# Six-layer windowed attention inside a fused kernel: unpadded queries, 64x32 score parts, a shorter norm, another order of instructions

## What was changed

Four edits, all in the windowed block. (1) The queries are kept without the zeros, in `qt`: one copy of 128 partitions instead of two of 64; the memsets of `qd` go. Each score matmul of 128 rows and 64 stationary columns becomes two of 64 rows and 32 columns, one for each head of the pair. (2) The matmuls with the values write their output through a strided view, so that it stands in token order, and the copy to `ot` is one instruction instead of two. (3) The lower bound of the squared norm (`tensor_scalar` with max on 128x8) goes; the logarithm gets a bias of 1e-35 and the upper bound of 1/norm is the first operation of a `scalar_tensor_tensor` that replaces the `tensor_tensor`. (4) `WINDOW_BEATS` has other numbers, so the instructions of each engine come in another order.

```diff
--- before.py
+++ after.py
@@ -161,6 +161,7 @@
 
     sb = lambda n, s: ctx.enter_context(nc.sbuf_tensor(n, s, F32))
     g.ident, g.mean_of, g.centred, g.eps = sb("ident", [128, 128]), sb("mean_of", [128, 128]), sb("centred", [128, 128]), sb("eps", [128, 1])
+    g.tiny = sb("tiny", [128, 1])
     g.x_all, g.y_all = sb("x_all", [128, TOK]), sb("y_all", [128, TOK])
 
 
@@ -595,6 +596,7 @@
         def _(e):
             e.memset(g.eps[:, :], EPS).then_inc(eps_set, 1)
             e.memset(start[:, 128:256], 0.0).then_inc(start_set, 1)
+            e.memset(g.tiny[:, :], 1e-35)
             e.memset(half[:, :], -0.5).then_inc(half_set, 1)
             g.window_state.clear(e)
             by_beat(s.on_gpsimd(e) for s in streams)
@@ -619,11 +621,11 @@
 
 
 WINDOW_BEATS = {
-    "period": 56.6, "lag": 19.1, "part": 2.62, "qk": 4.18, "square": 0.47, "ss": 1.67, "rnorm": 2.31, "hat": 3.3,
-    "cos": 3.93, "sin": 4.35, "rot": 5.33, "turn": 6.67, "turned": 6.92, "values": -0.04, "next_values": 2.67, "v_copy": 1.25, "unit0": 11.59,
-    "unit1": 14.97, "unit2": 21.35, "unit3": 26.33, "max": 1.52, "exp": 3.11, "sum": 4.24, "norm": 4.77, "p_turn": 6.4, "p_copy": 7.06,
-    "av": 8.89, "o_copy": 9.64, "out0": 33.35, "out1": 37.67, "ffn": 40.41, "centre": 0.45, "y1": -7.16, "ln_square": 1.38, "var": 4.63,
-    "rstd": 4.86, "ln_norm": 6.53, "up": 7.3, "gelu": 8.26, "gated": 9.29, "down": 10.11, "y2": 14.65, "table": -19.49, "move": 12.21,
+    "period": 53.78, "lag": 19.52, "part": 2.52, "qk": 4.37, "square": 0.62, "ss": 1.92, "rnorm": 2.86, "hat": 3.02, "cos": 4.66,
+    "sin": 6.3, "rot": 7.03, "turn": 7.11, "turned": 8.46, "values": 2.25, "next_values": 2.85, "v_copy": 1.8, "unit0": 11.95,
+    "unit1": 16.52, "unit2": 21.23, "unit3": 25.83, "max": 1.95, "exp": 2.99, "sum": 3.64, "norm": 5.61, "p_turn": 5.98, "p_copy": 7.57,
+    "av": 8.53, "o_copy": 10.4, "out0": 32.51, "out1": 37.73, "ffn": 39.82, "centre": 0.48, "y1": -8.38, "ln_square": 2.91, "var": 2.84,
+    "rstd": 6.12, "ln_norm": 6.77, "up": 7.48, "gelu": 10.11, "gated": 9.46, "down": 9.61, "y2": 13.93, "table": 2.33, "move": -26.19,
 }
 
 
@@ -656,7 +658,7 @@
         self.base, self.wmask = sb("base", [128, 4, CH, DH]), sb("wmask", [128, CH, 128])
 
         self.wmask16, self.ident16 = sb("wmask16", [128, CH, 4, 128], BF16), sb("ident16", [128, 128], BF16)
-        self.qd, self.kt = ([sb(f"{n}_{z}", s) for z in range(SEQ)] for n, s in (("qd", [128, 2, HP // 2, 4, 2 * WIN]), ("kt", [128, HP, WIN + T])))
+        self.qt, self.kt = ([sb(f"{n}_{z}", s) for z in range(SEQ)] for n, s in (("qt", [128, 2, HP // 2, 128]), ("kt", [128, HP, WIN + T])))
         self.vs, self.pt = ([sb(f"{n}_{z}", s) for z in range(SEQ)] for n, s in (("vs", [128, CH, INNER]), ("pt", [128, 2, HP // 2, 2, 2, 64])))
         self.loaded = loaded
 
@@ -673,7 +675,6 @@
     def clear_others(self, e):
 
         for z in range(SEQ):
-            e.memset(self.qd[z][:, :, :, :, :], 0.0)
             e.memset(self.pt[z][:, :, :, :, :, :], 0.0)
 
     def masks(self, e, g):
@@ -718,11 +719,11 @@
                 flat = work[:, :, :].rearrange("p a (h t) -> p (a h) t", t=T)
                 self.ge, self.h, self.xn, self.lnb = flat[:, 0:3, :], flat[:, 4:7, :], flat[:, 8, :], flat[:, 9:11, :]
                 self.ss, self.rn = sb("ss", [128, 2, 8]), sb("rn", [128, 2, 8])
-                self.qd, self.kt, self.vs, self.pt = state.qd[z], state.kt[z], state.vs[z], state.pt[z]
+                self.qt, self.kt, self.vs, self.pt = state.qt[z], state.kt[z], state.vs[z], state.pt[z]
                 self.v = sb("v", [128, CH, INNER])
                 self.pr, self.mx, self.den = sb("pr", [128, 2, 8, 64]), sb("mx", [128, 2, 8]), sb("den", [128, 2, 8])
                 self.y1, self.xs = sb("y1", [128, T]), sb("xs", [128, T])
-                self.qk, self.squared, self.ssum, self.ss_max = done("qk", PARTS), done("squared", PARTS), done("ssum", PARTS), done("ss_max", PARTS)
+                self.qk, self.squared, self.ssum = done("qk", PARTS), done("squared", PARTS), done("ssum", PARTS)
                 self.log, self.rnorm, self.hatted = done("log", PARTS), done("rnorm", PARTS), done("hatted", PARTS)
                 self.cos_part, self.sin_part = done("cos_part", PARTS), done("sin_part", PARTS)
                 self.rotated = [done("rot_q", PARTS // 2), done("rot_k", PARTS // 2)]
@@ -790,8 +791,10 @@
                     hp = 4 * x + y
                     for a in range(4):
                         c0 = 128 * y + 64 * (a // 2)
-                        m = e.matmul(bank[64 * (a % 2):64 * (a % 2) + 64, c0:c0 + 64], self.qd[:, u % 2, y, a, :],
-                                     self.kt[:, hp, 128 * t + 32 * a:128 * t + 32 * a + 64], start=False, stop=y == 3 and a >= 2)
+                        for p in range(2):
+                            r, o = slice(64 * p, 64 * p + 64), 64 * (a % 2) + 32 * p
+                            m = e.matmul(bank[o:o + 32, c0:c0 + 64], self.qt[r, u % 2, y, 32 * a:32 * a + 32],
+                                         self.kt[r, hp, 128 * t + 32 * a:128 * t + 32 * a + 64], start=False, stop=y == 3 and a >= 2)
                 m.then_inc(self.score.sem, 1)
                 yield self.beat(l, UNIT[u] + B["p_turn"])
                 e.wait_ge(*self.norm.of(l, u))
@@ -810,7 +813,8 @@
                     for a1 in range(2):
                         for p in range(2):
                             h0 = 128 * (4 * x + y) + 64 * p
-                            m = e.matmul(self.B[3][64 * p:64 * p + 64, 128 * y + 64 * a1:128 * y + 64 * a1 + 64], (self.vs, self.v)[a1][:, t, h0:h0 + 64],
+                            o = self.B[3][64 * p:64 * p + 64, 128 * y:128 * y + 128].rearrange("p (b a q) -> p a b q", a=2, b=2)[:, a1, :, :]
+                            m = e.matmul(o, (self.vs, self.v)[a1][:, t, h0:h0 + 64],
                                          self.pt[:, u % 2, y, a1, :, 32 * p:32 * p + 32], start=True, stop=True)
                 m.then_inc(self.av.sem, 1)
 
@@ -857,8 +861,8 @@
                 e.activation(self.sq[:, n % 2, :], self.B[n % 2][:, :], ACT.Square).then_inc(self.squared.sem, 1)
                 yield self.beat(l, PART[n] + B["rnorm"])
                 rn = self.rn[:, n % 2, :]
-                e.wait_ge(*self.ss_max.of(l, n))
-                e.activation(rn, self.ss[:, n % 2, :], ACT.Ln).then_inc(self.log.sem, 1)
+                e.wait_ge(*self.ssum.of(l, n))
+                e.activation(rn, self.ss[:, n % 2, :], ACT.Ln, bias=g.tiny[:, :]).then_inc(self.log.sem, 1)
                 e.wait_ge(*self.log.of(l, n))
                 e.activation(rn, rn, ACT.Exp, scale=-0.5).then_inc(self.rnorm.sem, 1)
                 yield self.beat(l, PART[n] + B["turned"])
@@ -866,10 +870,7 @@
                 if j == 0:
                     if t:
                         e.wait_ge(*self.score.of(l, x))
-                    for p in range(2):
-                        r = slice(64 * p, 64 * p + 64)
-                        a = e.activation(self.qd[r, x, :, :, 32 * p:32 * p + 32],
-                                         self.B[2][r, :].rearrange("p (h a q) -> p h a q", h=4, a=4), ACT.Copy)
+                    a = e.activation(self.qt[:, x, :, :], self.B[2][:, :].rearrange("p (h q) -> p h q", h=4), ACT.Copy)
                 else:
                     a = e.activation(self.kt[:, 4 * x:4 * x + 4, WIN + 128 * t:WIN + 128 * t + 128], self.B[2][:, :].rearrange("p (h q) -> p h q", h=4), ACT.Copy)
                 a.then_inc(self.turned.sem, 1)
@@ -898,10 +899,7 @@
                 a.then_inc(self.p_copied.sem, 1)
                 yield self.beat(l, UNIT[u] + B["o_copy"])
                 e.wait_ge(*self.av.of(l, u))
-                for a1 in range(2):
-                    a = e.activation(self.ot[:, 4 * x:4 * x + 4, 128 * t:128 * t + 128].rearrange("p h (b a q) -> p h b a q", a=2, b=2)[:, :, :, a1, :],
-                                     self.B[3][:, :].rearrange("p (h a b q) -> p h a b q", h=4, a=2, b=2)[:, :, a1, :, :], ACT.Copy)
-                a.then_inc(self.o_copied.sem, 1)
+                e.activation(self.ot[:, 4 * x:4 * x + 4, 128 * t:128 * t + 128], self.B[3][:, :].rearrange("p (h q) -> p h q", h=4), ACT.Copy).then_inc(self.o_copied.sem, 1)
 
             def feed_forward_on_scalar(self, e, l):
                 cols = w.cols[:, l % 2, :]
@@ -935,14 +933,13 @@
                 if n >= 2:
                     e.wait_ge(*self.log.of(l, n - 2))
                 e.tensor_reduce(ss, self.sq[:, n % 2, :].rearrange("p (h d) -> p h d", h=8), AX.X, ALU.add).then_inc(self.ssum.sem, 1)
-                e.wait_ge(*self.ssum.of(l, n))
-                e.tensor_scalar(ss, ss, 1e-24, None, ALU.max).then_inc(self.ss_max.sem, 1)
                 yield self.beat(l, PART[n] + B["hat"])
                 e.wait_ge(*self.rnorm.of(l, n))
                 if n >= 2:
                     e.wait_ge(*self.sin_part.of(l, n - 2))
                     e.wait_ge(*self.cos_part.of(l, n - 2))
```

(3 more changed lines are left out.)

## The program it belongs to

```python
def l2norm(t):
    return t / jnp.maximum(jnp.linalg.norm(t, axis=-1, keepdims=True), 1e-12)

def attn_layer(x, Wqkv, qs, ksc, Wo):
    q, k, v = jnp.split(x @ Wqkv, 3, -1)             # 16 heads of 64
    q = l2norm(q) * qs
    k = l2norm(k) * ksc
    q = q * cos * scale + rotate_half(q) * sin * scale
    k = k * cos / scale + rotate_half(k) * sin / scale
    # 32 queries of a window against 64 keys: its own window and the one before
    sim = jnp.einsum('bhwie,bhwje->bhwij', bq, bk2) * QK_SCALE
    attn = jax.nn.softmax(jnp.where(mask, -big, sim), -1)
    return jnp.einsum('bhwij,bhwje->bhwie', attn, bv2).reshape(b, n, 1024) @ Wo

for i in range(6):
    x = attn_layer(shift_tokens(x), Wqkv[i], q_scale[i], k_scale[i], Wo[i]) + x
    x = ffn_layer(shift_tokens(x), ln_g[i], ln_b[i], W1[i], b1[i], W2[i], b2[i]) + x
```

## The kernel as it stood

| what | value |
|---|---|
| median of 3 runs | 902.31 us (902.02 to 903.15) |
| the profiled execution | 902.83 us |
| span of its slowest core (core 3) | 901.1 us |
| spans of the eight cores | 894.8 to 901.1 us |
| mean granted TensorE clock, by core | 0.920 to 0.937 |
| busy share: PE, PEld, DVE, ACT, POOL | 82%, 56%, 75%, 60%, 47% |
| the six layers of windowed attention | from about 62 to about 582 us of the span |

### Its profile

One profiled execution on the slowest core, in us unless ns is written; L12 is line 12 of the kernel. 1 busy time (PEld: TensorE's weight loads), 2 busy tenths in 40 slices (PEclk: granted clock), 3 DMA queues, 4 the chain that ended last, 5 costly groups with the idle time before them and its releaser, 6 DMA issues. The chain is left out here.

```text
span 901.1 us, 16857 instructions; the slowest of 8 cores (894.8 to 901.1 us)
## 1 busy us (share of the span) xinstructions
PE 736.4 (82%) x6229; PEld 505.6 (56%) x6229; DVE 673.1 (75%) x1360; ACT 544.9 (60%) x1270; POOL 426.1 (47%) x432
## 2 busy tenths in 40 slices
PE   6877888898988888897989898678885868698883
PEld 4844565566556655664566466456674656144461
DVE  3648986997789589959886988235699647889545
ACT  3326866687667777667766687436662637256532
POOL 1716764674476357726772675030897081700000
PEclk9899999999999999999999999969896888589997
DMA  8211100320131013101500110020201001100000
GB/s 244 88 32 42 43 2 18 107 85 1 42 124 42 2 41 126 43 1 42 166 2 1 41 43 2 5 90 0 77 1 32 16 4 52 36 7 2 1 1 12
DMA packets 18594, 38.67 MB, mean 43 GB/s; under 512 B 6216, under 2 KB 12360, under 8 KB 16464
## 3 DMA queue, kind: packets, MB, share of 16 engines
q1 hardware_dynamic: 18512, 37.59, 14.2%
HBM read 24.21 MB, written 0.26 MB: 27 GB/s over the span
## 5 line engine op out<-in xcount | busy, mean ns | idle before, releaser
L1018 POOL TENSOR_TENSOR wb_work<-wb_work,wb_tab 128x256 f32<-128x256 f32 x192 | 171.4, 913 | 113.1 <-DVE wb_work L945 112.6
L761 PE MATMUL bank<-wb_w_qkv,wb_ysh 128*128 128x512 f32 x192 | 106.1, 642 | 1.5 <-DVE wb_work L945 0.9
L1029 POOL TENSOR_TENSOR wb_pr<-wb_pr,wb_den 128x512 f32<-128x512 f32 x48 | 55.9, 1165 | 85.9 <-DVE wb_den L974 85.9
L767 PE MATMUL bank<-ident,wb_work 128*128 128x128 f32 x384 | 60.6, 282 | 23.6 <-POOL wb_work L1023 13.5
L945 DVE TENSOR_TENSOR wb_work<-bank,wb_rn 128x512 f32<-128x512 f32 x96 | 65.9, 686 | 16.5 <-ACT wb_rn L863 16.5
L937 DVE TENSOR_REDUCE wb_ss<-wb_work 128x8 f32<-128x512 f32 x96 | 65.0, 678 | 17.6 <-ACT wb_work L857 17.5
L952 DVE TENSOR_TENSOR wb_work<-wb_work,wb_tab 128x512 f32<-128x512 f32 x96 | 73.0, 761 | 1.7 <-issue 0.2
L767 PEld LDWEIGHTS bank<-ident,wb_work 128*128 128x128 f32 x384 | 42.7, 141 | 52.5 <-POOL wb_work L1023 25.0
L857 ACT ACTIVATE wb_work<-bank 128x512 f32<-128x512 f32 x96 | 56.5, 590 | 24.2 <-PE bank L761 23.2
L1023 POOL TENSOR_TENSOR wb_work<-wb_work 128x512 f32<-128x512 f32 x48 | 64.1, 1335 | 9.8 <-DVE wb_work L952 3.8
L780 PE MATMUL bank<-wb_w_qkv,wb_ysh 128*128 128x512 f32 x96 | 54.9, 656 | 15.5 <-DVE wb_ysh L999 9.6
(11 more groups left out here) (478 smaller groups left out, 1852.4 us busy)
## 6 DMA issues: line engine op xcount, KB each, us to landing
wb_w_qkv<-in_L_ffn_Wqkv SPq DMA_DIRECT2D x6, 1536.0 KB, 8.5
wb_vs<-wb_v SPq DMA_DIRECT2D x12, 768.0 KB, 5.2
wb_w_o<-in_wb_wo SPq DMA_DIRECT2D x6, 512.0 KB, 9.2
wb_w<-in_L_ffn_W SPq DMA_DIRECT2D x6, 341.0 KB, 9.4
wb_vs<-wb_v SPq DMA_DIRECT2D x12, 128.0 KB, 5.3
wb_w<-in_wb_w SPq DMA_DIRECT2D x6, 192.0 KB, 9.2
sk_operands<-sk_PQ SPq DMA_DIRECT2D x2, 512.0 KB, 5.3
wb_scales<-in_wb_scales SPq DMA_DIRECT2D x6, 128.0 KB, 4.4
```

What stands on the lines that cost most here:

```text
L761: e.matmul(self.B[n % 2][:, :], self.ysh[:, 128 * t:128 * t + 128], w.w_qkv[:, l % 2, f:f + 512], start=True, stop=True).then_inc(self.qk. ...
L767: m = e.transpose(self.B[2][:, 128 * y:128 * y + 128], self.ra[:, n % 2, 2 * y:2 * y + 2, :].rearrange("p a b -> p (a b)"), g.ident[:, :])
L1018: a = e.tensor_tensor(rb[:, :, o:o + 32], hat[:, :, s:s + 32], tab[:, l % 2, 2 * j + 1, t:t + 1, o:o + 32].to_broadcast([128, 8, 32]), ALU ...
```

## Measured

Run time went down by 5.3%.

| | before | changed |
|---|---|---|
| median | 902.71 us (902.02 to 903.22, 8 runs) | 854.44 us (854.12 to 855.81, 8 runs) |
| ratio, 95% interval | | 0.9467 (0.9457 to 0.9478) |
| span of the slowest core | 901.1 us | 853.0 us |
| end of the six layers in that span | 582.3 us | 534.8 us |

The kernel became 48.3 us faster, and the stage 47.5 us shorter: nearly all of it lies in the six layers. The busy time by engine over that stretch answers to the earlier trace rows; the columns are the same.

What follows compares the result with a forecast made beforehand. It took TensorE and VectorE together, with short chains between them, to bound the six layers. 25 us from VectorE plus 10 from ScalarE, less 16 of PE, gave about 20 us faster: 882 us, range 858 to 922.

Steps and rivals of the forecast that it cites:

- the new order was counted as neutral: The changed order of each engine's instructions in the six layers was expected to neither gain nor lose time.
- The charge for the scores: On TensorE, doubled score instructions might cost 0.65 us more a unit, 31 us in all; half was taken, 16 us.
- The alternative that the prediction named: On TensorE, four column groups run together, so 64-column score instructions go at about 18 ns and cost nothing.
- its strongest way to the slower side: Row halves share one bank, taking turns at 64 ns; 4.1 us a unit, about 940 us; slower overall had 0.28.
- The shares of the two engines: Half of the 50 us off VectorE comes through, 25 us, and a third of ScalarE's 30 us, 10 us.
- A small error in the path: The max and the doubled query copy were said to sit in the chain from a projection to its transpose.
- The sum for the edits: 35 us gained from work off VectorE and ScalarE, less 16 us of PE for scores: about 20 us faster.
- the forecast busy time: Query copies were to lose half of 57 us, leaving 48 of 599 ns, 29 us; output copies some 2 us.

## Afterwards

### Why the prediction was wrong

The prediction said 882 us with a range of 858 to 922, and faster; measured were 854.4 us. The direction was right, the gain of 48.3 us more than twice the 20 forecast.

**The main cause of the outcome.** The new order of instructions and the single query copy made the gain together. With the norm edit taken back the kernel took 858.7 us, so 44 of the 48 us are there without it. The new order alone, put into the old kernel, gave 22 us (880.65 us). The three edits of the work alone, in the old order, gave 20.5 us (881.99 us). In the new order the second query copy costs 27.0 us when it is put back (881.5 us); in the old order the query edit and the output edit together were worth 4.9 us (886.9 us with the norm edit alone, 882.0 us with all three).

**The step that failed: the new order was counted as neutral.** It was worth 22 us with no work removed, and 27.6 us on top of the edits (882.0 to 854.4). Most of the 22 us overlaps with what the norm edit does. With the padded queries left in, the norm edit alone gave 15.7 us, the new order alone 22, and both together, with the output edit, again 22 (880.9 us). The trace shows how. The 128x8 max on VectorE, which works from SBUF to SBUF, took a median of 663 ns in the old order and 173 ns in the new one, 52.3 and 32.5 us in all. In the old order 71 of the 96 took more than 200 ns, and each of these ended 0.03 us after a GpSimd instruction ended; in the new order it was 45 of the 96. Three of them, and GpSimd's instructions beside them, in the kernel before:

```profile
251.01 0.67 DVE L939 TENSOR_SCALAR wb_ss<-wb_ss 128x8 f32<-128x8 f32 x1
...
255.92 0.17 DVE L939 TENSOR_SCALAR wb_ss<-wb_ss 128x8 f32<-128x8 f32 x1
...
260.72 0.30 DVE L939 TENSOR_SCALAR wb_ss<-wb_ss 128x8 f32<-128x8 f32 x1
```

```profile
249.47 2.17 POOL L1018 TENSOR_TENSOR wb_work<-wb_work,wb_tab 128x256 f32<-128x256 f32 x2 [4.05 <-DVE wb_work L945]
...
254.02 1.85 POOL L1018 TENSOR_TENSOR wb_work<-wb_work,wb_tab 128x256 f32<-128x256 f32 x2
259.60 1.39 POOL L1029 TENSOR_TENSOR wb_pr<-wb_pr,wb_den 128x512 f32<-128x512 f32 x1 [3.73 <-DVE wb_den L974]
```

The first max ends at 251.68 us, the GpSimd pair at 251.64; the third at 261.02, GpSimd's at 260.99; the second starts at 255.92, just after GpSimd ended at 255.87, and takes 0.17 us. ScalarE's wait for the max fell from 70.9 to 18.0 us by the order alone. The Trainium skill, "SBUF — State Buffer", section "Who interferes with whom", says that a VectorE instruction in a 2-port mode, which a `tensor_scalar` can enter, and a GpSimd instruction exclude each other for the whole of an instruction. The trace agrees, with the ends 0.03 to 0.04 us apart.

The max cannot explain the 27.6 us that the order gives on top of the edits, since there is no max in those kernels. There the gain needs the single query copy: with the second copy put back, the kernel with everything else changed took 881.5 us. With the padded queries and their two copies the order gave 6 us on top of the norm edit (886.9 to 880.9 us, the output edit included). Which of the many moved instructions make the difference stays open.

**The charge for the scores was wrong.** The prediction took 16 us for twice as many score matmuls. They cost nothing: 56.0 us of TensorE for 3,072 instructions against 55.5 us for 1,536, and the kernel with the wide matmuls and two copies (880.9 us) took the time of the kernel with the small ones and two copies (881.5 us). The alternative that the prediction named, four column groups side by side at about 18 ns apiece, is what happened, at 16 ns. For the same reason its strongest way to the slower side, the two halves of the rows taking turns in one bank at 4.1 us a unit, did not occur: a unit takes 1.10 us. That way led to 940 us, which lay outside the range of 858 to 922 that the prediction gave.

**The shares of the two engines were the wrong way round for the new order.** From their busy shares (VectorE 82%, ScalarE 70% of the stage) the prediction let half of VectorE's 50 us come through and a third of ScalarE's 30. In the new order the max put back on VectorE costs 4.2 us, and the second query copy put back on ScalarE costs 27.0 us: nearly all of its 28 us. In the old order it was closer to what was forecast: the norm edit alone gave 15.7 of the 20.5 us of all edits. With the copy put back, VectorE waits 28.9 us instead of 14.6 for ScalarE's exponentials, and TensorE stands idle for 51 us of the stage instead of 35, in many small waits.

**A small error in the path.** The prediction placed the doubled copy between a projection and its transpose. It copies what the transpose has written, so it stands behind the transpose and ahead of the scores.

**One agreement is a coincidence.** The sum for the edits, 35 us less 16 us of scores, is close to the 20.5 us that they gave in the old order, but no score charge exists, so the 35 us were too much there: two errors cancelled.

**What held.** The copies lost the forecast busy time, 28 and 2 us. The max's 52.3 us are gone, but VectorE's product with the rotary table grew from 73.0 to 81.5 us in the new order, so VectorE lost 42 us and not 50. The norm edit had a cost that the prediction left out: the logarithm with a bias from SBUF takes 297 ns instead of 209, 8.5 us more of ScalarE over 96 of them, on the very engine whose length counts in the new order. That this is why the edit gives only 4 us there is argued, and no run separates it.

### What to carry to other kernels

Where engines run fixed queues at 70 to 90% busy, as here, don't weigh an edit by busy shares, and don't count a changed order as neutral without a run: the same edit was worth 16 us in one order and 4 in the other, and one copy on ScalarE, at 71% busy, cost 27 us in one order, where in the other its removal and one more edit together were worth 5. Ask of each removed instruction which instructions stand behind it in its queue, and who waits for those. Two changes can also remove the same wait, and then they don't add. When a tiny VectorE instruction between SBUF tiles shows several times its shortest duration, compare its end with the ends of GpSimd's instructions; if they coincide, moving it may give as much as removing it. And before a wait in front of a matmul is believed, check that the records of the instruction ahead of it are there.

### What the hardware showed that was not expected

Score matmuls of 64 rows, 32 columns and 64 moving columns, in float32, rotating over four column groups and two row halves, start every 16 ns, at a granted clock of 1.00 (the level of 2.4 GHz) over the 1.1 us of the unit; those of 128 rows by 64 columns went every 34 ns. Two products of 512 columns, of two instructions each, started 0.86 us apart back to back, 0.84 ns a column, so as an estimate 64 columns alone take 54 ns, and 16 ns means that more than three instructions ran side by side. The Trainium skill, "TensorEngine Tiling (Array Packing)", section "Performance Considerations", gives each matmul about 60 cycles of overhead, and its section "Restrictions and Gotchas" says that different row tiles can't access the same PSUM bank at the same time. As an estimate from that page, with the 60 cycles read as the least spacing, 64 instructions at 25 ns would be 1.6 us a unit. The trace disagrees with both statements for this pattern: 64 instructions in 1.03 us, with both row halves writing one bank, into different column groups. The measurement decides.

A bias read from SBUF made a 128x8 logarithm of ScalarE 88 ns longer (297 against 209 ns). The Trainium skill, "ScalarE: Activation LUTs", section "What ACT_TABLE_LOAD costs", gives about 93 ns for each such operand; the trace agrees.
